# A six-layer decoder kernel: the odd half of the window attention's mixed values masked on ScalarE instead of VectorE

### Which function is being tuned?

```python
def _L0_xattn_ref(x, cond, Wq, bq, Wk, bk, Wv, bv, Wo, bo):
    HEADS, WINDOW = 8, 16                       # head size 128 / 8 = 16
    q = _pointwise(Wq, bq, x)                   # x is layer-normalised
    k, v = _pointwise(Wk, bk, cond), _pointwise(Wv, bv, cond)
    # k, v padded by 8 and 7; k_win, v_win: the 16 neighbours of each position
    dots = jnp.einsum('bhdt,bhdtw->bhtw', qh, k_win) * scale
    attn = jax.nn.softmax(dots, axis=-1)
    out = jnp.einsum('bhtw,bhdtw->bhdt', attn, v_win)
    return _pointwise(Wo, bo, out.reshape(B, C, T))
...
x = x + _L0_attn_ref(_layernorm(x), ...)
x = x + _L0_xattn_ref(_layernorm(x), ctx_4096, ...)
```

### What does the change do?

ScalarE gets a new step `odd_half`: after the copy of the sums it waits for bank 6, copies the odd half with a per-partition 0/1 scale into `odd_o`, drains and signals; VectorE waits for that signal in place of doing the multiply and its drain. Separately, in the self-attention, the first two tiles are normalised one after the other (statistics, apply, statistics, apply) and no longer both statistics first.

```diff
@@ self_attention, VectorE
-                norm.vector(v, 0)
+                for p in range(2):
+                    norm.stats_one(v, 0, p)
+                    norm.apply_one(v, 0, p)
@@ window_attention, VectorE, taken(n, ...)
                     v.wait_ge(full[out], out_turn)
-                    even, odd = (PS[:, out, :].rearrange("p (i e q) -> p i e q", e=2, q=NQ)[:, :, e, :] for e in range(2))
-                    nc.vector.tensor_scalar(odd_o[:, :, :], odd, par[:, 3:4], None, ALU.mult)
-                    v.drain()
+                    v.wait_ge(odd_ready, n + 1)
+                    even = PS[:, out, :].rearrange("p (i e q) -> p i e q", e=2, q=NQ)[:, :, 0, :]
                     nc.vector.scalar_tensor_tensor(o[:, p, GROUP * i:GROUP * (i + 1), :], even, par[:, 2:3], odd_o[:, :, :],
                                                    ALU.mult, ALU.add).then_inc(free[out], 1)
@@ window_attention, ScalarE
+                def odd_half(n, where):
+
+                    out, out_turn = where
+                    if not is_first(n):
+                        act.wait_ge(out_taken, n)
+                    act.wait_ge(full[out], out_turn)
+                    odd = PS[:, out, :].rearrange("p (i e q) -> p i e q", e=2, q=NQ)[:, :, 1, :]
+                    nc.scalar.activation(odd_o[:, :, :], odd, ACT.Copy, scale=par[:, 3:4])
+                    act.drain().then_inc(odd_ready, 1)
@@ step, ScalarE
                             summed(b if i else b - 1, slot, (i - 1) % GROUPS, at((p, i, "sum"), it, last))
+                            odd_half(n - 1, at((p, i, "out"), it, last))
                         if not is_first(n, 2):
                             act.wait_ge(out_taken, n - 1)
                         exponentials(n, i % 2, (0, 1))
...
                 summed(BATCHES - 1, 1, GROUPS - 1, at(("end", "sum"), PAIRS, True))
+                odd_half(GROUPS * BATCHES - 1, at(("end", "out"), PAIRS, True))
```

More of the change, by code:

```diff
@@ L803, in window_attention @@
         out_taken = sem("out_taken")
+        odd_ready = sem("odd_ready")
         rsum_ready = sem("rsum_ready")
```

### What does the profiler show before the change?

One profiled execution on the slowest core, in us unless ns is written; L12 is line 12 of the kernel. 1 busy time (PEld: TensorE's weight loads), 2 busy tenths in 40 slices (PEclk: granted clock), 3 DMA queues, 4 the chain that ended last, 5 costly groups with the idle time before them and its releaser, 6 DMA issues. The chain is left out here.

```text
span 4362.2 us, 61368 instructions
## 1 busy us (share of the span) xinstructions
PE 4052.3 (93%) x19554; PEld 2321.9 (53%) x19554; DVE 2889.6 (66%) x6346; ACT 1805.2 (41%) x3555; POOL 794.6 (18%) x617
## 2 busy tenths in 40 slices
PE   8999999899997999989688999999999997899899
PEld 4555544566665455456355555555656553444454
DVE  4555555566665544348888888888888854888533
ACT  3334344355554111036565555556565532333100
POOL 0000000111112555610102121303021210100344
PEclk9999999999998999999899999999999998999999
DMA  4001001222234244488486889888989876444221
GB/s 145 30 29 43 29 29 34 92 103 103 95 103 149 105 161 161 178 301 279 164 288 230 312 292 323 284 314 280 330 281 326 295 266 210 135 140 147 89 96 68
DMA packets 206200, 767.61 MB, mean 176 GB/s; under 512 B 22785, under 2 KB 40578, under 8 KB 203906
## 3 DMA queue, kind: packets, MB, share of 16 engines
q1 hardware_dynamic: 205954, 764.45, 50.8%
HBM read 654.79 MB, written 84.41 MB: 169 GB/s over the span
## 5 line engine op out<-in xcount | busy, mean ns | idle before, releaser
L2463 PE MATMUL g_ps<-g_ring,g_xT 128*128 128x344 f32 x3584 | 1061.8, 458 | 59.4 <-ACT g_u L2341 22.2
L2463 PEld LDWEIGHTS g_ps<-g_ring,g_xT 128*128 128x128 f32 x3584 | 686.0, 192 | 427.8 <-ACT g_u L2341 25.3
L2543 PE MATMUL g_ps<-g_ring,g_sT 128*128 128x512 f32 (+1 forms) x1232 | 533.8, 593 | 5.6 <-ACTq L2378 4.1
L2364 ACT ACTIVATE g_spare_act<-g_high,g_small 128x1504 bf16<-128x1504 uint16 x256 | 394.3, 1541 | 313.7 <-DVE g_small L2121 193.5
L2364 ACT ACTIVATE g_spare_act<-g_low,g_small 128x1504 bf16<-128x1504 uint16 x256 | 394.2, 1541 | 173.7 <-DVE g_small L2121 159.2
L2543 PEld LDWEIGHTS g_ps<-g_ring,g_sT 128*128 128x128 f32 (+1 forms) x1232 | 232.2, 190 | 294.8 <-issue 291.1
L2094 DVE TENSOR_SCALAR_CACHE_REDUCE g_spare<-g_low,g_small 128x1248 uint16<-128x1248 uint16 x256 | 376.4, 1507 | 7.7 <-issue 4.0
L2094 DVE TENSOR_SCALAR_CACHE_REDUCE g_spare<-g_high,g_small 128x1248 uint16<-128x1248 uint16 x256 | 376.2, 1507 | 1.4 <-issue 0.2
L628 PE MATMUL a_ps<-a_wqkv,a_xT 128*128 128x512 f32 x768 | 337.7, 593 | 0.0
L564 ACT ACTIVATE a_probs<-a_ps,a_nmax 128x128 f32<-128x128 f32 x512 | 181.3, 366 | 218.6 <-DVE a_nmax L475 210.4
L628 PEld LDWEIGHTS a_ps<-a_wqkv,a_xT 128*128 128x128 f32 x768 | 142.8, 191 | 161.9 <-issue 161.9
(11 more groups left out here) (298 smaller groups left out, 6031.0 us busy)
## 6 DMA issues: line engine op xcount, KB each, us to landing
g_ring<-w_sums SPq DMA_DIRECT2D x256, 688.0 KB, 5.0
g_ring<-in_w_gu SPq DMA_DIRECT2D x192, 688.0 KB, 5.2
g_ring<-w_down_sums SPq DMA_DIRECT2D x160, 512.0 KB, 4.6
g_ring<-in_w_down SPq DMA_DIRECT2D x120, 512.0 KB, 4.6
x<-k_xr SPq DMA_DIRECT2D x80, 512.0 KB, 2.9
k_xn<-x SPq DMA_DIRECT2D x80, 512.0 KB, 5.5
k_xr<-x SPq DMA_DIRECT2D x64, 512.0 KB, 6.0
m_blocks<-in_w_gu SPq DMA_DIRECT2D x16, 1376.0 KB, 9.0
```

The source lines that it names most:

```text
L2364: nc.scalar.activation(spare_act[:, p, :], keys[:, p, DVE_COLS:I], ACT.Sign, scale=-1.0, bias=trial[:, p:p + 1], accum_out=signs[:, p:p + 1])
L2463: last = nc.tensor.matmul(PS[:, bank, 0:WIDE], xT[:, half, a, c, :], ring[:, slot, c * WIDE:(c + 1) * WIDE], start=(c == 0), stop=(c == HC ...
L2543: last = nc.tensor.matmul(PS[:, DOWN_BANK[k], :], sT[0:q, DOWN_PRODUCTS[k][0], c + h, :], ring[0:q, slot, h * BANK:(h + 1) * BANK], start= ...
```

### How fast was the old version?

| | before |
|---|---|
| time, median of 3 runs | 4366.37 us |
| the profiled execution's own time, and its span | 4364.0 us, 4362.2 us |
| TensorE matmul busy, whole span | 4052.3 us (93%) |
| VectorE / ScalarE / GpSimd busy, whole span | 2889.6 / 1805.2 / 794.6 us |
| window attention, first and last of its score matmuls start | 793.0 and 1357.0 us |
| of 1100 to 1200 us: TensorE / VectorE / ScalarE busy | 94.44 / 69.11 / 54.45 us |
| of 1200 to 1300 us: TensorE / VectorE / ScalarE busy | 94.72 / 65.08 / 56.43 us |
| L960, multiply of the odd half, x64 | 483 ns, median |
| L962, merge, x64 | 484 ns, median |

### Faster or slower?

New time over old: 1.0029, so close to no change.

| | before | after |
|---|---|---|
| time, median (lowest to highest), 7 runs each | 4368.44 us (4362.36 to 4375.55) | 4382.16 us (4373.52 to 4391.06) |
| ratio, 95% interval | | 1.0029 [1.0017, 1.0041] |
| profiled execution: its own time, span | 4364.0, 4362.2 us | 4374.6, 4372.8 us |
| first score product to the end of the last output product, window attention | 592.1 us | 598.1 us |
| from the first wide product (512 columns) of layer 3 to the start of the last `k_wbase` product of layer 6 | 2948.7 us | 2953.3 us |

The account below looks back on a forecast made before the run. TensorE, busy some 94% of the window attention's steady stretch, was taken as the bound, so its next instruction's timing counts. Terms 10 + 3 - 3 + 0.8, near 11 us slower, gave 4377 us, range 4367 to 4384.

Parts of the forecast that it names:

- the third group costs 0.67 us x 15 = 10 us: Window attention, third group of a batch: the copy delays table load, exponentials and key copies, so next scores wait; 10 us.
- ScalarE's copy takes 0.38 us plus a hand-off of 0.28 us: Plain group of the window attention: 0.66 us against 0.56 us before, so no gain, at worst 0.1 us lost.
- the other groups add 0.1 us x 32 = 3 us: Window attention, groups other than third and fourth: about 0.1 us lost in each of 32, 3 us.
- 0.2 us x 16 = 3 us come back in the fourth group: Window attention, fourth group: VectorE saves 0.55 us, of which perhaps 0.2 us x 16 = 3 us reaches TensorE.
- the start loses 0.8 us: Self-attention start: second tile's multiply comes 1.2 us later or more, the first projection waits; about 0.8 us lost.
- strongest counter-argument: Window attention: cheaper ScalarE-VectorE drain and earlier scores hide the late third group, leaving 4365 us; within 0.2% had chance 0.39.

Follow-up runs that it names:

- window part only: Kernel before with all 64 odd-half multiplies of the window attention moved to ScalarE, the start's normalisation order as before: 4377.36 us against 4365.87, ratio 1.0024.

### Why was the prediction right, and where its terms were off?

The prediction was 4377 us (4367 to 4384), slower by 11 us; measured were 4382.16 us against 4368.44, ratio 1.0029 [1.0017, 1.0041], or 7 to 18 us. The direction and the main mechanism held; several sizes didn't, and that 11 us lies so near the measured 13.7 us is partly luck, as the terms that the traces show make about 8 us.

**The main cause.** In the third group of each batch ScalarE comes late out of the logarithm, and its masking copy goes between the copy of the sums and the table load that the exponentials need; all that ScalarE does until the next keys are in place moves back, and TensorE's next scores wait for those. The step, from one start of the scores to the next, grows from 7.94 to 8.45 us, 6.8 us over 15 batches: from the copy of the sums to the table load ScalarE takes 0.92 us where it took 0.40, and from there to the next scores 3.8 us in both kernels. With only these 16 groups' multiply given back to VectorE, and the start as before, the kernel took 4365.92 us against 4365.87 before, ratio 1.0000 [0.9987, 1.0012], and the step 7.93 us; with all 64 on ScalarE and the start as before it took 4377.36 us, ratio 1.0024 [1.0014, 1.0034]. With only these 16 on ScalarE the step was 8.46 us, and the kernel took 4371.58 us, ratio 1.0011 [0.9998, 1.0025], which by itself doesn't decide. With the logarithm left out the step with the copy in it was 7.90 us.

**Step "the third group costs 0.67 us x 15 = 10 us": right in kind, too large.** It costs 0.51 us, 6.8 us in all. The prediction took 0.38 us for the copy and 0.28 us until ScalarE goes on behind its drain, one after the other and behind the end of the copy of the sums. In the trace the copy takes 0.47 us, ScalarE goes on to the table load 0.17 us after it (1081.97 + 0.47 to 1082.61), and the copy starts at 1081.97, 0.10 us before the copy of the sums ends (1081.69 + 0.38). The Trainium skill, page "ScalarE: Activation LUTs", section "What ACT_TABLE_LOAD costs", says that back-to-back activations overlap by about 93 ns; the trace agrees. In its first half the step was also too large: the key projection was to move by 0.5 us and moved by 0.33 us (from 4.81 to 5.14 us after the start of the scores).

**Step "ScalarE's copy takes 0.38 us plus a hand-off of 0.28 us": both terms wrong, the sum 0.07 us off.** The copy takes 0.47 us, and the hand-off from its end to VectorE's merge 0.12 us (1081.97 + 0.47 to 1082.56): 0.59 us, not 0.66. The 0.28 us was read from a hand-off to TensorE and doesn't carry over to VectorE. The copy of the sums, the same size from the same kind of bank, takes 0.38 us; what differs is the per-partition scale, and that the odd half is read in pieces. Other copies of the changed kernel out of the same banks point to the scale: 512 elements took 592 ns with no per-partition operand (79 partitions), 684 ns with a bias and 774 ns with a bias and a scale (128 partitions), about 0.09 us for each:

```profile
L1056 ACT ACTIVATE w_vT<-w_ps x64: 592/592/595, 804.4 to 1354.0; 79x512 f32<-79x512 f32 x64
L1053 ACT ACTIVATE w_kpad<-w_ps,k_bias x32: 680/684/687, 789.7 to 1334.8; 128x512 f32<-128x512 f32 x32
L1049 ACT ACTIVATE w_q<-w_ps,k_qbias,k_par x32: 767/774/778, 786.6 to 1326.4; 128x512 f32<-128x512 f32 x32
```

The same section of the Trainium skill gives about 93 ns for each operand that is read per partition, and 0.47 - 0.38 = 0.09 us agrees with it.

**Step "the other groups add 0.1 us x 32 = 3 us": half.** Only 16 of the 32 do. The second group grows by 0.09 us (1.5 us in all). The first group, in the second batch of each pair, gets 0.28 us shorter: there VectorE comes late out of the previous batch's output and normalisation, TensorE waited 0.51 us for the merge and now waits 0.23 us, 1.7 us less over eight batches. The two lines, before and after:

```profile
1057.42 0.45 PE L1147 MATMUL w_ps<-k_w,w_cpad 128*79 128x128 f32 x2 [0.51 <-DVE w_o L962]
```

```profile
1064.92 0.45 PE L1161 MATMUL w_ps<-k_w,w_cpad 128*79 128x128 f32 x2 [0.23 <-DVE w_o L964]
```

**Step "0.2 us x 16 = 3 us come back in the fourth group": at most 1 us does; 1.7 us come back in the first.** In the fourth group VectorE does save its multiply, but the exponentials start 0.16 us later behind the copy (0.86 us after the start of the turn, where it was 0.70), TensorE's second turn waits 0.49 us for the first of them, where it was 0.34, and the step stays at 7.85 to 7.93 us (7.90 before). The profile names VectorE for the 0.49 us in some of these steps, but what VectorE wrote last is for the turn after. Two of them in the changed kernel:

```profile
1057.34 1.12 PE L1192 MATMUL w_ps<-k_ident,w_sc 128*79 128x128 f32 x8 [0.49 <-DVE w_sc L954]
1235.46 1.12 PE L1192 MATMUL w_ps<-k_ident,w_sc 128*79 128x128 f32 x8 [0.49 <-ACT w_pT L1102]
```

The kernel's loop takes a pair of batches in a pass. Five fourth groups end at its jump back and one where the loop is entered; these six took 68.1 us together before and 66.9 us after. With the third group's copy alone on ScalarE they took 68.0 us, with all but the third group's on ScalarE 66.9 us, so this 1 us goes with the change as well; no run shows by what way.

**Step "the start loses 0.8 us": too large.** With the new order of the normalisations alone the second tile's multiply came 1.05 us later, not 1.2, the first projection 0.43 us later, and the kernel took 4365.70 us, ratio 0.9997 [0.9986, 1.0008].

**What it left out.** After the last mix nothing is left to hide ScalarE's work, and the copy now stands ahead of the last logarithm. The last output product waits 6.26 us for the division, where it waited 5.16 us; +1.1 us, before and after:

```profile
1380.70 3.78 PE L1204 MATMUL w_ps<-w_o,k_w 128*128 128x512 f32 x4 [5.16 <-DVE w_o L971]
```

```profile
1386.72 3.42 PE L1218 MATMUL w_ps<-w_o,k_w 128*128 128x512 f32 x4 [6.26 <-DVE w_o L973]
```

**What stays open.** The terms found in the traces make 6.8 + 1.5 - 1.7 + 1.1 + 0.4 = about 8 us, and about 7 us with the six fourth groups at the loop's entry and jumps. The first groups right behind a jump take 10 to 15 us each, longer at a lower granted clock, and can't show so small a term. Either sum lies at the low end of the interval of 7 to 18 us; the median difference is 13.7 us. In the two traces the untouched layers 3 to 6 took 2948.7 and 2953.3 us, but in four further kernels they took between 2948.2 and 2955.1 us without going with any edit. Part of the rest may go with TensorE's clock. Over 35 runs of the kernel before, a run is the longer the lower its mean granted clock (correlation -0.71), and the 12 runs with all 64 copies on ScalarE and the start as before had a mean clock of 0.9678, those 35 of 0.9687. An estimate with one slope of time against clock for all 82 runs of these experiments leaves 8.8 us (standard error 1.1) for that kernel at equal clock, instead of 11.5 us; its traced terms make 7.7 us. Whether the lower clock was chance or the change's doing is not settled, nor whether the change costs something beyond the 8 us.

The prediction's strongest counter-argument, that a cheaper hand-off and VectorE's freed time would hide the late third group and leave 4365 us, had one true premise (0.12 us) and one that held in the first group of eight batches only (0.28 us), too little to turn the sum.

### What carries over to other kernels?

Moving work to the engine with the lower busy share (ScalarE 54% against VectorE 69% in the steady stretch) gained here only where the giving engine ended a wait, and cost where the taking engine was late. So look at every kind of step of a pipeline: 16 of 64 steps made most of the loss. Leaving out the steps that follow the logarithm took the loss away, but made no gain either: 4365.92 us against 4365.87. Freeing a bank earlier was worth nothing while the queue of another engine ended the same step: with the bank 0.27 us earlier the step was still 8.51 us.

ScalarE loads a table twice per batch here, 1.28 us each. The Trainium skill, page "ScalarE: Activation LUTs", section "Table sets: the hidden batching unit", names one table set that holds both the exponential and the logarithm; no run here shows what that would save.

### What did the runs show of the hardware?

- The same ScalarE copy of 128x256 fp32 out of PSUM took 0.38 us with a fixed scale and 0.47 us with a per-partition one. VectorE's multiply of that size with a per-partition factor took 0.48 us.
- A hand-off through a drain from ScalarE took 0.12 us to VectorE's start and 0.28 us to TensorE's; ScalarE itself went on to its table load 0.17 us after the copy.
- The first group of the first batch in a pair, right behind the loop's jump, took 10.3 us in some passes and up to 14.8 us in others, before and after alike. In three of 14.6 to 14.8 us the mean granted clock was 0.65, so part of them ran at 1.2 GHz; in one of 10.3 us it was 1.00. TensorE had stood idle about 2 us at the jump ahead of long and short ones alike (2.07 us ahead of a long one, 1.98 us ahead of a short one), so the idle time alone doesn't tell them apart. Windows of the kernel with the window part only (us from the start, busy us of each engine, granted clock, DMA share, GB/s), a long step behind a jump and a step with no jump ahead of it:

```profile
1019.10:1033.90 14.80, 14.77 (x136) 12.16 (x136) 4.00 (x9) 4.89 (x9) 3.71 (x4) 0.65 0.47 161
1057.80:1068.10 10.30, 10.07 (x137) 8.26 (x135) 5.70 (x12) 4.67 (x9) 0.00 (x0) 1.00 0.63 214
```

A long one costs 3 to 4.5 us, up to half of what the change does. The five steps behind a jump took 64.6 us together in the trace of the kernel before, 61.8 us in that of the changed kernel and 71.9 us in that of the window part alone. That is one reason why single runs of these kernels say little at this size of difference, and the intervals between score starts say much.
